# Two feed-forward units convolved inside the last round of cross attention, two more ahead of the last block's moments

### Which function is being tuned?

```
x = x + L0_attn(layernorm(x))
x = x + L0_xattn(layernorm(x), ctx, ctx, mask)
x = x + L0_ffn(layernorm(x))

def L0_ffn(x, w1, conv_w, conv_b, w2):
    h = bit_linear(x, w1)                  # 256 -> 1024, x in 8-bit levels per token
    h = depthwise_conv1d(h, conv_w, conv_b)  # three taps along the tokens
    h = silu(h)
    return bit_linear(h, w2)               # 1024 -> 256, h in 8-bit levels per token
```

### What does the change do?

Units 0 and 1 are begun in the last round, at steps 8 to 11, in half units of 384 tokens: TensorE multiplies into the two PSUM banks that turned tiles use, and VectorE takes all three taps from there into a buffer `conv_ahead`. The turned tiles of the first 1024 tokens move from steps 8 and 9 to steps 6 and 7; those of the next 512 move from step 11 to behind the barrier, where all four copies stand in one place. Behind the barrier the units start at 2. Units 2 and 3 are convolved ahead of the moments of the last 512 tokens, unit 4 ahead of their normalisation. The load of ScalarE's table for the square root is no longer made ahead of the barrier. The SiLUs and peak reductions of the first units come later than before and catch up two to a unit (`reads_at`), with one reduction between a unit's two passes.

```diff
-LT_STEPS = {8: (0, 1), 9: (2, 3), 11: (4, 5)}
+LT_STEPS = {6: (0, 1), 7: (2, 3)}
+AHEAD_STEP = 8
...
             copy_out(ROUNDS - 1)
             out_rows(ROUNDS - 1)
-            preload(ACT.Sqrt)
...
+            def convolve_ahead(n):
+                f, piece = divmod(n, 2)
+                h, to = lt_banks[n % 2], cross.ahead[:, f, piece * AHEAD_PIECE:(piece + 1) * AHEAD_PIECE]
+                if n == 0:
+                    dve.wait_ge(cw_ready, 1)
+                dve.wait_ge(cross.ahead_full, n + 1)
+                nc.vector.tensor_scalar(to, h[:, 1:1 + AHEAD_PIECE], cw_scaled[:, 3 * f + 1:3 * f + 2], cb_sb[:, f:f + 1],
+                                        ALU.mult, ALU.add).then_inc(cross.ahead_centre, 1)
+                dve.wait_ge(cross.ahead_centre, n + 1)
+                nc.vector.scalar_tensor_tensor(to, h[:, 0:AHEAD_PIECE], cw_scaled[:, 3 * f:3 * f + 1], to, ALU.mult, ALU.add).then_inc(cross.ahead_left, 1)
+                dve.wait_ge(cross.ahead_left, n + 1)
+                nc.vector.scalar_tensor_tensor(to, h[:, 2:2 + AHEAD_PIECE], cw_scaled[:, 3 * f + 2:3 * f + 3], to, ALU.mult, ALU.add).then_inc(cross.ahead_done, 1)
...
+                    if r == ROUNDS - 1 and 0 <= k - AHEAD_STEP < 2 * AHEAD:
+                        convolve_ahead(k - AHEAD_STEP)
...
+            def hidden_ahead(n):
+                f, piece = divmod(n, 2)
+                a = piece * AHEAD_PIECE
+                if n < 2:
+                    pe.wait_ge(cross.lt_copied, 4)
+                    pe.wait_ge(cross.edges, 2)
+                    pe.wait_ge(w_rounded, 3 * 8)
+                else:
+                    pe.wait_ge(cross.ahead_done, n - 1)
+                for c in range(CH):
+                    for part in range(2):
+                        last = nc.tensor.matmul(lt_banks[n % 2][:, 0:AHEAD_PIECE + 2], w1q[:, c, f * P:(f + 1) * P],
+                                                cross.xT[part][:, c, a:a + AHEAD_PIECE + 2], start=c == 0 and part == 0, stop=c == CH - 1 and part == 1)
+                last.then_inc(cross.ahead_full, 1)
...
+                    if r == ROUNDS - 1 and 0 <= k - AHEAD_STEP < 2 * AHEAD:
+                        hidden_ahead(k - AHEAD_STEP)
...
-LAST_LEVELS = 5
+CATCH_UP = AHEAD + 3
+LAST_LEVELS = FT - 2
...
+def reads_at(i):
+
+    lag = 2 * (i - CATCH_UP)
+    if lag < 0:
+        return []
+    return [n for n in (lag, lag + 1) if n < i - 1] if lag + 1 <= i - 2 else [n for n in (i - 2,) if n < UNIT_COUNT]
...
             def last_levels():
-                pe.wait_ge(quantiser.levels_ready, QB)
-                for m in (6, 7):
+                pe.wait_ge(quantiser.levels_ready, EARLY)
+                for m in (4, 5, 6, 7):
+                    if m >= 6:
+                        pe.wait_ge(quantiser.levels_ready, QB)
+                        pe.wait_ge(lt_copied, m - 1)
                     turn_levels(nc, y_ps[m % 2][:], turned_levels(quantiser.parts, xT, m)[0], ident_h).then_inc(lt_full, 1)
...
-            hidden(0)
-            hidden(1)
-            for i in range(UNIT_COUNT + FT + 10):
-                if 0 <= i - 2 < UNIT_COUNT:
-                    peaks_up(i - 2)
+            hidden(AHEAD)
+            hidden(AHEAD + 1)
+            for i in range(AHEAD, UNIT_COUNT + FT + 10):
+                for n in reads_at(i):
+                    peaks_up(n)
                 if i == LAST_LEVELS:
                     last_levels()
...
-            for i in range(UNIT_COUNT + FT + 10):
+            for i in range(AHEAD, UNIT_COUNT + FT + 10):
                 if i < UNIT_COUNT:
                     centre(i)
-                if i == 1:
+                if i == AHEAD + 2:
                     quantiser.roots(act, last_tiles, 2)
                     preload(ACT.Silu)
-                if 1 <= i <= UNIT_COUNT:
+                    for n in range(AHEAD + 1):
+                        silu(n)
+                elif i == AHEAD + 3:
+                    silu(i - 2)
+                    silu(i - 1)
+                elif AHEAD + 3 < i <= UNIT_COUNT:
                     silu(i - 1)
...
             heads.inverse(dve, ROUNDS - 1)
-            for t in range(QT):
-                heads.moments(dve, (QB - 1) * QT + t, ROUNDS)
-            dve.wait_ge(quantiser.moments_done, TILES)
-            quantiser.variances(last_tiles)
-            for i in range(UNIT_COUNT + FT + 10):
+            for i in range(AHEAD, UNIT_COUNT + FT + 10):
+                reads = reads_at(i)
                 if i < UNIT_COUNT:
-                    sides(i)
-                if i == 1:
+                    left(i)
+                for n in reads[:-1]:
+                    largest(n)
+                if i < UNIT_COUNT:
+                    right(i)
+                if i == AHEAD + 1:
+                    for t in range(QT):
+                        heads.moments(dve, (QB - 1) * QT + t, ROUNDS)
+                    dve.wait_ge(quantiser.moments_done, TILES)
+                    quantiser.variances(last_tiles)
+                if i == AHEAD + 2:
                     dve.wait_ge(quantiser.std_ready, 2)
                     quantiser.normalise(dve, QB - 1, normed[:])
+                for n in reads[-1:]:
+                    largest(n)
                 if i == LAST_LEVELS:
-                    for m in (6, 7):
+                    for m in (4, 5, 6, 7):
                         dve.wait_ge(lt_full, m + 1)
                         copy_levels(nc, y_ps[m % 2][:], turned_levels(quantiser.parts, xT, m)[1]).then_inc(lt_copied, 1)
-                if 0 <= i - 2 < UNIT_COUNT:
-                    largest(i - 2)
```

More of the change, by code:

```diff
@@ L53 @@
 AX = mybir.AxisListType
+LATE = 2 * 8224 + 2048 + 64 + 1024
+AHEAD = 2
+AHEAD_WIDE = 6 * P
+AHEAD_PIECE = AHEAD_WIDE // 2
 def keys_in(kt):
@@ L112, in __init__ @@
         self.lt_copied = sem("lt_copied")
+        ahead_end = late.end - LATE
+        ahead = Map(nc, ahead_end - AHEAD * AHEAD_WIDE * 4, ahead_end)
+        self.ahead = ahead.place("conv_ahead", [P, AHEAD, AHEAD_WIDE])
+        self.ahead_full = sem("ahead_full")
+        self.ahead_centre = sem("ahead_centre")
+        self.ahead_left = sem("ahead_left")
+        self.ahead_done = sem("ahead_done")
         self.feats_at = area.at
@@ L148, in build @@
         KEPT = 24 * 1024
-        LATE = 2 * 8224 + 2048 + 64 + 1024
         kept = Map(nc, top - KEPT, top)
@@ L184, in build @@
         cw_ready = sem("cw_ready")
-        cross_attention(nc, cross, cross_area.copy_from_here(top - KEPT - LATE), x_sb, quantiser, preload, stats, ident, ident_h, ones_f, sem, v_steps,
-                        w1, w2, w1q, w2q, wmean, wmean_inv, cw_sb, cw_scaled, cw_ready)
-        feed_forward(nc, area.copy_from_here(top - KEPT - LATE), cross, x_sb, out, stats, ident, ident_h, w1q, w2q, cb_sb, cw_scaled, cw_ready,
+        cross_attention(nc, cross, cross_area.copy_from_here(top - KEPT - LATE - AHEAD * AHEAD_WIDE * 4), x_sb, quantiser, preload, stats, ident, ident_h, ones_f, sem, v_steps,
+                        w1, w2, w1q, w2q, wmean, wmean_inv, cw_sb, cb_sb, cw_scaled, cw_ready)
+        feed_forward(nc, area.copy_from_here(top - KEPT - LATE - AHEAD * AHEAD_WIDE * 4), cross, x_sb, out, stats, ident, ident_h, w1q, w2q, cb_sb, cw_scaled, cw_ready,
                      quantiser, preload, sem, v_steps)
@@ L1231, in split, with cross_attention @@
         nc.gpsimd.tensor_tensor(part(2), src, part(0), ALU.subtract).then_inc(self.tok_ready, 1)
-def cross_attention(nc, cross, area, x_sb, quantiser, preload, stats, ident, ident_h, ones_f, sem, v_steps, w1, w2, w1q, w2q, wmean, wmean_inv, cw_sb, cw_scaled, cw_ready):
+def cross_attention(nc, cross, area, x_sb, quantiser, preload, stats, ident, ident_h, ones_f, sem, v_steps, w1, w2, w1q, w2q, wmean, wmean_inv, cw_sb, cb_sb, cw_scaled, cw_ready):
     with ExitStack() as st:
@@ L1647, in hidden @@
                 pe.wait_ge(lt_copied, 4 if b == 0 else 8)
-                if i >= 2:
-                    pe.wait_ge(centre_done, i - 1)
-                    pe.wait_ge(conv_done, i - 1)
+                if i >= AHEAD + 2:
+                    pe.wait_ge(centre_done, i - 1 - AHEAD)
+                    pe.wait_ge(conv_done, i - 1 - AHEAD)
                 n = e - a + 2
@@ L1732, in centre @@
                 b, f, a, e = cut(i)
-                act.wait_ge(h_full, i + 1)
-                if i >= NCONV:
+                act.wait_ge(h_full, i + 1 - AHEAD)
+                if i >= AHEAD + NCONV:
                     act.wait_ge(silu_done, i - NCONV + 1)
@@ L1740, in silu @@
                 b, f, a, e = cut(i)
-                act.wait_ge(conv_done, i + 1)
-                nc.scalar.activation(act_out[:, f, a:e], conv[i % NCONV][:, 0:e - a], ACT.Silu).then_inc(silu_done, 1)
+                if i < AHEAD:
+                    act.wait_ge(cross.ahead_done, 2 * (i + 1))
+                    source = cross.ahead[:, i, :]
+                else:
+                    act.wait_ge(conv_done, i + 1 - AHEAD)
```

(11 more changed lines are left out.)

### Where does the old version spend its time?

How to read it: one execution, slowest core, us unless ns; L and a number is a source line. 1 busy time by engine, 2 the same in 40 slices (tenths; PEclk the granted TensorE clock), 3 DMA queues, 4 the chain that set the end, 5 groups by cost and what they waited for, 6 DMA issues and landing times. The chain is left out here.

```text
span 928.9 us, 17988 instructions
## 1 busy us (share of the span) xinstructions
PE 838.8 (90%) x7086; PEld 373.3 (40%) x7086; DVE 727.9 (78%) x1386; ACT 639.8 (69%) x1153; POOL 194.3 (21%) x264
## 2 busy tenths in 40 slices
PE   8989889999798799999999999999999998957666
PEld 5556656555455323222232222222232222325444
DVE  4746754645344789999999999999999997559976
ACT  1223534213222789999999999999999999855783
POOL 2321333000000001033123313331001001611661
PEclk9999999999998889999999999999999998988997
DMA  9000000000000200000000000000000000000002
GB/s 292 24 23 0 2 1 1 1 1 1 0 1 1 91 2 1 2 2 2 2 1 3 2 1 2 2 2 1 2 2 2 2 2 1 2 0 1 1 13 79
DMA packets 8993, 13.29 MB, mean 14 GB/s; under 512 B 1037, under 2 KB 7118, under 8 KB 8654
## 3 DMA queue, kind: packets, MB, share of 16 engines
q1 hardware_dynamic: 8910, 12.15, 3.9%
HBM read 9.92 MB, written 2.10 MB: 13 GB/s over the span
## 5 line engine op out<-in xcount | busy, mean ns | idle before, releaser
L1384 ACT ACTIVATE xprobs<-xs_ps 128x512 f32<-128x512 f32 x819 | 435.9, 597 | 28.1 <-PE xs_ps L1515 14.4
L1412 DVE TENSOR_REDUCE part_max<-m_ps 128x1 f32<-128x512 f32 x704 | 426.6, 678 | 13.6 <-PE m_ps L1491 11.7
L1526 PE MATMUL xo_ps<-xprobs,values_sb 128*32 128x256 f32 (+1 forms) x3328 | 268.8, 394 | 12.2 <-ACT outT L1360 6.9
L1515 PE MATMUL xs_ps<-q_feats,key_feats 52*128 52x512 f16 x819 | 246.4, 386 | 5.6 <-ACT xprobs L1384 4.1
L1491 PE MATMUL m_ps<-key_feats,q_feats 50*128 50x512 f16 x704 | 216.0, 384 | 0.0
L1526 PEld LDWEIGHTS xo_ps<-xprobs,values_sb 128*32 128x32 f32 (+1 forms) x3328 | 67.5, 108 | 150.3 <-ACT xprobs L1384 124.4
L1515 PEld LDWEIGHTS xs_ps<-q_feats,key_feats 52*128 52x128 f16 x819 | 54.2, 94 | 178.1 <-ACT xprobs L1384 142.8
L549 ACT ACTIVATE probsT<-tp 128x512 f32<-128x512 f32 (+3 forms) x43 | 23.4, 544 | 134.0 <-PE tp L956 134.0
L970 PE MATMUL o_ps<-v_sb,probsT 128*128 128x256 f32 x302 | 78.5, 386 | 3.5 <-DVE x_sb L792 3.4
L970 PEld LDWEIGHTS o_ps<-v_sb,probsT 128*128 128x128 f32 x302 | 52.9, 190 | 15.2 <-issue 7.0
L1191 POOL TENSOR_TENSOR normal<-out_sb,xtotal_inv 128x256 f32<-128x256 f32 x16 | 9.9, 619 | 213.3 <-DVE xtotal_inv L1201 213.3
(11 more groups left out here) (259 smaller groups left out, 1058.4 us busy)
## 6 DMA issues: line engine op xcount, KB each, us to landing
out_dram<-x_sb SPq DMA_DIRECT2D x8, 256.0 KB, 2.1
x_sb<-x_dram SPq DMA_DIRECT2D x3, 512.0 KB, 9.8
cos_sb<-cos_dram SPq DMA_DIRECT2D x4, 256.0 KB, 5.3
sin_sb<-sin_dram SPq DMA_DIRECT2D x4, 256.0 KB, 5.4
ctx_sb<-ctx_in_dram SPq DMA_DIRECT2D x1, 1024.0 KB
q_feats<-max_rows SPq DMA_DIRECT2D x64, 2.0 KB
w1f<-w_dram SPq DMA_DIRECT2D x1, 1024.0 KB, 5.6
w2f<-w_dram SPq DMA_DIRECT2D x1, 1024.0 KB, 7.6
```

Source lines behind the costliest of these rows:

```text
L1384: nc.scalar.activation(probs[n % 2][0:keys, h, :], score_bank(r, k, h)[0:keys, :], ACT.Exp, scale=1.0 / GAIN).then_inc(exps_done, 1)
L1412: nc.vector.tensor_reduce(parts[:, t, h, c:c + 1], bank[:], AX.X, ALU.max).then_inc(max_read, 1)
L1515: nc.tensor.matmul(score_bank(r, k, h)[0:keys, :], key_feats[half, (r % GROUPS * HG + h) // 2, k * P:k * P + keys], q_feats[r % GROUPS][ha ...
L1526: last = nc.tensor.matmul(o_ps[h * 32:(h + 1) * 32, cols], values_sb[0:keys, k, g * HG + h, :], probs[n % 2][0:keys, h, cols], start=k == ...
```

### How fast was the old version?

| | |
|---|---|
| median of 3 runs | 932.12 us (930.74 to 932.32) |
| the profiled execution's own time, its span | 930.88 us, 928.9 us |
| busy share of TensorE, VectorE, ScalarE, GpSimd | 90%, 78%, 69%, 21% |
| VectorE's first work behind the barrier | at 822.15 us |
| VectorE's peaks of the first block | at 863.05 us |
| a step of the last round without turned tiles | 2.13 us |
| a pass of VectorE over 768 tokens of `h_ps`, mean | 1.01 us (0.94 to 1.03 in the chain) |
| a peak reduction of a unit of 768 tokens, mean | 0.95 us (0.87 in the chain) |
| granted TensorE clock, 820 to 830, 830 to 840, 850 to 860 us | 0.72, 0.80, 1.00 |
| VectorE busy, 810 to 820, 850 to 860 us | 1.29 of 10 us, 9.89 of 10 us |

### What was expected?

The prediction took VectorE to pace the kernel where the change acts. Its terms, -0.4 - 3.9 + 1.3 + 1.95 + 2.9, gave about +1.9 us, so 934.1 us, between 930.4 and 936.2 us.

### Did it help?

Change in run time: +0.26%.

The kernel with the change takes 934.34 us (median of 20 runs, 929.47 to 936.58), the kernel before 931.66 us (20 runs, 930.56 to 933.31). The ratio is 1.0026, with a 95% interval of 1.0019 to 1.0033: slower by 2.4 us (1.8 to 3.1). Measured again later, beside other kernels, the change took 932.89 us and the ratio was 1.0012 (1.0002 to 1.0022), or 1.1 us. The profiled execution took 931.64 us with a span of 929.7 us, so it is one of the quicker ones.

What follows compares the result with a forecast made beforehand.

Steps and rivals of the forecast that it cites:

- The barrier opens 0.4 us earlier: End of the last round: half units lengthen it by 1.1 us, ScalarE's table load and warm-up (1.5 us) leave it.
- A half unit: Last round, ahead of the barrier: each of four adds about 0.73 us to TensorE, half of the 1.46 us unit.
- VectorE loses four passes and gains two copies, -2.6 us: VectorE behind the barrier: four passes of 0.97 us leave (-3.9 us), two copies come (+1.3 us).
- The moments come out of idle time, +1.95 us: VectorE behind the barrier: moments (1.4 us) and their aggregation (0.55 us) now stand between passes.
- New waits behind the normalisation, 4.2 us for 1.34 us: VectorE waits of about 0.5, 2.3 and 1.4 us in the new order, TensorE at half pace: +2.9 us.
- The wait put at 2.3 us: Behind the normalisation: VectorE waits as a unit's matmuls stand between transposes, with TensorE at half pace.
- The wait for the four copies: Behind the normalisation: unit 8 must wait for all four copies ahead of the next transposes, 1.4 us.
- What follows the first scales moves with that point: After the first block's peaks: order unchanged, so later work should shift with that point.
- The way to the other side: Behind the normalisation: TensorE keeps full pace, first two waits shrink to 0.5 us together, ending near 931.8 us.

### Why was the prediction right in its time, and only partly in its reasons?

The prediction was 934.1 us, with a range of 930.4 to 936.2 us; measured were 934.34 us. The forecast terms add up to 1.85 us on the 932.12 us known then, so 934.0 us. Against the kernel before the change cost 2.4 us (1.8 to 3.1) in the first measurement and 1.1 us (0.2 to 2.0) in the second.

**The main cause.** The change has two halves that nearly cancel. Beginning two units in the last round, in VectorE's idle time, takes time off; the new order of VectorE's work behind the barrier puts about as much on, or more. The clearest measurement had TensorE filled by matmuls that compute nothing needed, so that in the traces its granted clock is 1.00 from the normalisation through the first scales (the reduction that opens the scales of the first block's second rounding). Relative to the unaltered kernel before, that kernel so filled took 0.9974, the early units with the old order 0.9949 and the whole change 0.9982. So the early units (with the table load and the copies where the change has them) were worth 0.25%, 2.4 us, and the order cost 0.33%, some 3 us; each ratio is known to about 0.13%, each difference to about 0.2%. The traces show 2.29 us of the order's price between the barrier and the first scales: moments and variances between passes 1.95 us, waits 1.82 us for 0.44 us, less a first pass that starts 1.06 us sooner. The runs in which the filled change fell back in pace do not make this price: its eight runs at a mean granted clock of 0.981 or more have a median of 929.1 us, 0.25% under the kernel before in the same session, still short of the 0.51% of the early units with the old order. Without filling the same comparison gave 1.84 us: with the early units kept and the old order put back, the kernel took 931.05 us, for 932.89 us of the change in the same session. With the new order and no early units it took 936.58 us, 0.54% more than the kernel before.

Half pace of TensorE costs time in all of these kernels. That the change suffers more from it than the kernel before is not shown by the times: filling took 0.26% off the kernel before, 0.30% (from 1.0012) to 0.44% (from 1.0026) off the change and 0.43% off the early units with the old order, each known to no better than 0.1 to 0.2%. Only off the new order without early units did it take more beyond the noise, 0.65%.

**The barrier opens 0.4 us earlier.** About right. The trace of the change gained 0.3 us on the first trace of the kernel before (24.70 us for 25.01 us from the same instruction of the last round). Where TensorE kept its full pace to the end of the round, the two are level (24.02 us for 24.16 us). A half unit (the matmuls of 384 tokens begun in one step of the last round) cost 0.83 us, not 0.73 us, and a step with one took 2.54 us for 2.13 us.

**VectorE loses four passes and gains two copies, -2.6 us.** Right: with the kernel before and the early units in the old order both filled, the stage from the barrier to the first scales fell from 39.44 to 37.37 us, by 2.07 us, with no waits in the first and 0.44 us in the second, so the work itself fell by some 2.5 us.

**The moments come out of idle time, +1.95 us.** Right in size. What was not seen is that this is half repaid when the barrier finds TensorE at full pace, since the first pass then no longer waits behind the moments: it came 2.67 us behind the barrier in the filled change, and 3.73 us behind it with the old order. In the first trace of the change, where TensorE ran at half pace there, it came after 3.93 us and nothing was repaid.

**New waits behind the normalisation, 4.2 us for 1.34 us.** The mechanism was right and the size somewhat too large: 3.04 us in the first trace of the change, 3.44 us in the second. The wait put at 2.3 us, behind a unit and six transposes at half pace, was 0.76 us in the first, where TensorE was back at full pace in the middle of that unit (2.19 us, not 2.72 us, and then 0.82 us, not 1.48 us). In the second the unit took the forecast 2.72 us and the wait was 1.93 us. The wait for the four copies was 1.31 us in both, as forecast (1.4 us). So from the same instruction of the last round to the first scales the change lost 0.9 us between the first traces of the two kernels and 0.25 us between the second, not the forecast 1.9 us.

**What follows the first scales moves with that point.** This step failed. In the first trace of the change the next two stages were as before (23.96 and 20.10 us). In the second the stage between the first and second scales took 26.51 us for 23.95 us, as TensorE came out of its idle 2.97 us at half pace and VectorE waited 3.50 us in place of 0.95 us. Such a loss also stands in the traces of two altered kernels (25.27 us) and in neither of the two traces of the kernel before. As far as these traces tell, the time came out well in part by luck, with two errors of opposite sign: the loss up to the first scales put too high, the losses behind them left out.

**The way to the other side.** It said that with TensorE at full pace behind the normalisation the kernel would end near 931.8 us, no slower than before. With 26 matmuls added there that compute nothing needed, it took 931.15 us, ratio 1.0002 (0.9993 to 1.0012), and the first two waits fell to 0.31 us. This condition was read well.

**What stays open.** How often each kernel meets half pace at the scales is not known: the unaltered kernels have two traces each, and the places change from one execution to the next. So it is open how much of the 2.4 us stands behind the first scales in a typical run. Some of the 0.25% of the early units may be pace: from 820 to 830 us, around the barrier, the granted clock was 0.68 in the trace of the filled kernel before and 1.00 in that of the early units with the old order. The 1.95 us of moments were not put back by themselves, apart from the doubled reductions.

### What carries over to other kernels?

Moving work off the pacing engine into idle time is worth only what the order behind it lets through: here the units begun early took 0.25% off with TensorE filled, and moments and doubled reductions put between the passes gave it back. Before work is moved between two passes of the pacing engine, look whether it ran in a wait of that engine: it cost nothing there, and between the passes it costs its time (1.95 us here, half of it won back when the first pass could start sooner). Where TensorE idles at times and feeds the engine that paces, look at the granted clock behind each of its long idles, not only at its busy share.

### What did the runs show of the hardware that was not expected?

Matmuls that compute nothing needed made all four kernels faster, between 0.26% and 0.65%, although TensorE does more work. In the first trace of the change TensorE came out of an idle of 4.44 us at 841.90 us, and the granted clock was 0.83 from 840 to 850 us; with 26 matmuls added from 833.72 to 841.91 us, which left it an idle of 0.97 us there, it was 1.00. The Trainium skill, "TensorE: Matmul & The Clock Gate", section "What's actually happening", says that the throttled state is the default and that activity releases it; these rows agree.

The same instructions do not meet half pace at the same places. Twenty runs of the change took 929.47 to 936.58 us at mean granted clocks of 0.982 to 0.971, and in its two traces the first unit behind the barrier ran at half pace (2.74 us) in one and the first two units together at full pace (2.77 us) in the other. At the first scales alone this made 2.55 us between those two traces, so a difference of 2 us between two single traces need not come from a change; here the medians of many runs, and kernels with TensorE filled, told more.
